# An adaLN transformer block on one core: modulation in the first units, x rows ahead in the queue, statistics and bank reads on ScalarE, half of the odd associative products on GpSimd

## The diff under test

Modulation: all nine steps are made in units 0 to 3 over three banks (the two of the projection and TP), and the correction for even rows is split into two steps, in units 10 and 11; the arithmetic on GB moves behind the expert pipeline. Loads: rows of x for window g+2 are asked for ahead of the weights, and the weights of seven early experts (eight before) are spread over windows 1 to 4; nine experts (eight before) are loaded after the loop. Statistics of both norms in the loop, and the reading of the projection's banks, go from VectorE to ScalarE, which sums with accum_out (sums_of_x2 and squares_of_x2, cut from the diff, do on xr what the two functions for x do); the gating and the addition on VectorE become two operations on a whole tile. In odd units the associative product of the odd rows goes from VectorE to GpSimd, with one more copy of the values on ScalarE. The last window's norm stays on VectorE. The diff, cut:

```diff
-        MOD_STEP = {0: (0, 1), 1: (2,), 2: (3,)}
-        MOD_TP = {6: 4, 7: 5, 8: 6, 9: 7, 11: 2 * B}
+        MOD_STEP = {0: (0, 1), 1: (2, 3), 2: (4, 5), 3: (6, 7, 2 * B)}
+        MOD_BANK = (WO, WO + 1, TP)
+        FIX_AT = (10, 11)
...
+            def next_rows(g):
+                sp.wait_ge(tp1_done, KT * g)
+                sp.dma_start(rows(xa[:, :, :]), x_v[:, g // NW, g % NW, :, :, :]).then_inc(xa_in, 16)
...
                     sp.dma_start(x2_w[:, (g - 1) // NW, (g - 1) % NW, :, :, :], rows(xr)).then_inc(x2_out, 16)
+                    if g + 2 < NG:
+                        next_rows(g + 2)
...
-                if g == 1:
-                    for e in range(E - LATE):
+                if 1 <= g <= 4:
+                    for e in range(2 * g - 2, min(2 * g, E - LATE)):
...
             def modulation_rows(i):
-                bank = WO + i % 2 if i < B else TP
-                if i < B:
-                    wait(pe, modr_copied, i - 1)
+                bank = MOD_BANK[i % 3]
+                wait(pe, modr_copied, i - 2)
...
             def project_out(u):
                 if cb == 0:
-                    wait(pe, x2_done, g)
+                    wait(pe, rows_read, g)
...
             def copy_odd_values(u):
+                wait(act, odd_a_done, (u - 1) // 2 if u % 2 else 0)
+                if u % 2:
+                    act.activation(v_odd[:, 1, 1, :], ps[:, V + 1, HW:WIN], ACT.Copy, scale=gcol[:, cb, 1:2])
...
             def trigs(u):
+                wait(act, odd_a_done, u // 2 if u % 2 else 0)
+                if cb == 3 and g + 1 < NG:
+                    act.wait_ge(var1a_done, g + 1)
...
+            def read_rows(g):
+                act.wait_ge(wo_done, CB * (g + 1))
+                wait(act, tp2_done, KT * g)
+                for q in range(Q):
+                    last = act.activation(xn2[:, q, :], ps[:, WO + q // 2, (q % 2) * D:(q % 2 + 1) * D], ACT.Copy,
+                                          scale=isq[:, (g % NW) * Q + q:(g % NW) * Q + q + 1])
+                last.then_inc(rows_read, 1)
+            def sums_of_x(g):
+                act.wait_ge(xa_in, 16 * (g + 1))
+                for q in range(Q):
+                    last = act.activation(xa[:, q, :], xa[:, q, :], ACT.Copy, accum_out=su1[:, 0, q:q + 1])
+                last.then_inc(sum1_done, 1)
+                neg_mean(su1, nm1, sum1_done, 2 * g - 1, sum1_done)
+            def squares_of_x(g, u):
+                act.wait_ge(sum1_done, 2 * g)
+                act.wait_ge(trig_done, u + 2)
+                for q in range(Q):
+                    wait(act, sq1_done, Q * (g - 1) + q)
+                    act.activation(a_t[:, (q % 2) * D:(q % 2 + 1) * D], xa[:, q, :], ACT.Square, bias=nm1[:, q:q + 1],
+                                   accum_out=su1[:, 1, q:q + 1]).then_inc(sq1_done, 1)
+                var_eps(su1, ve1, sq1_done, Q * g, var1a_done)
+...
+                carry_sums(u)
+                if cb == 0 and g + 1 < NG:
+                    sums_of_x(g + 1)
                 if cb == 1 and g + 1 < NG:
+                    squares_of_x(g + 1, u)
+                if cb == 3 and g + 1 < NG:
                     ln_apply(xa, xa, rs1, sh1, rstd1_done, 2 * (g + 2), xn_done)
+                if cb == 3 and g:
+                    read_rows(g - 1)
+                if cb == 4 and g:
+                    sums_of_x2(g - 1)
                 if cb == 5 and g:
+                    squares_of_x2(g - 1)
+                if cb == 6 and g:
                     ln_apply(xn2, xr, rs2, sh2, rstd2_done, 2 * g, h2n_done)
-                carry_sums(u)
...
+            def add_rows(g):
+                dve.wait_ge(rows_read, g + 1)
+                v.tensor_tensor(xn2, xn2, modr[:, b, GA, :].unsqueeze(1).to_broadcast([P, Q, D]), ALU.mult).then_inc(gated_rows, 1)
+                dve.wait_ge(gated_rows, g + 1)
+                dve.wait_ge(xr_in, 16 * (g + 1))
+                v.tensor_tensor(xr, xr, xn2, ALU.add).then_inc(x2_done, 1)
...
             def assoc_products(u):
-                v.scalar_tensor_tensor(odd_a, half(V + s, 1), gcol[:, cb, 1:2], trig[:, s, :, 0:HW],
-                                       ALU.mult, ALU.mult).then_inc(dassoc_done, 1)
+                if u % 2 == 0:
+                    last = v.scalar_tensor_tensor(odd_a[:, s, :, :], half(V + s, 1), gcol[:, cb, 1:2], trig[:, s, :, 0:HW],
+                                                  ALU.mult, ALU.mult)
+                last.then_inc(dassoc_done, 1)
...
-            MOD_WORK = {3: ((GA, 0),), 4: ((GA, 1),), 5: ((GA, 2),), 6: ((GA, 3),), 10: ((CB1, 0),),
-                        11: ((GB, 0),), 12: ((GB, 1),), 13: ((GB, 2),), 14: ((GB, 3),)}
+            MOD_WORK = {3: ((GA, 0),), 4: ((GA, 1),), 5: ((GA, 2),), 6: ((GA, 3),), 7: ((CB1, 0),)}
...
-                if cb == 4 and g:
-                    read_heads(g - 1)
...
                 if cb == 4 and g:
-                    wait(dve, x2_done, g)
-                    ln_sums(xr, g - 1, ln2_chain)
+                    add_rows(g - 1)
...
+            def odd_assoc_products(u):
+                pool.wait_ge(vcopy_done, u + 1)
+                pool.wait_ge(trig_done, u + 1)
+                wait(pool, sassoc_done, u - 1)
+                gp.tensor_tensor(odd_a[:, s, :, :], v_odd[:, 1, s, :].unsqueeze(1).to_broadcast([P, 2, HW]), trig[:, s, :, 0:HW],
+                                 ALU.mult).then_inc(odd_a_done, 1)
...
                 if u + 1 < NU:
                     odd_products(u + 1)
+                    if u % 2 == 0:
+                        odd_assoc_products(u + 1)
-                if cb == 0 and g + 1 < NG:
-                    rstd(var1_done, rs1, sh1, ve1, nm1, g + 2, rstd1_done)
-                if cb == 4 and g:
-                    rstd(var2_done, rs2, sh2, ve2, nm2, g, rstd2_done)
+                if cb == 2 and g + 1 < NG:
+                    rstd(var1a_done, g + 1, rs1, sh1, ve1, nm1, g + 2, rstd1_done)
+                if cb == 6 and g:
+                    rstd(var2a_done, g, rs2, sh2, ve2, nm2, g, rstd2_done)
```

More of the change, by code:

```diff
@@ L80, in adaln_block @@
         egu_v = egu[:, :].rearrange("p (e k n) -> p e k n", e=E, k=KT)
-        LATE = 8
+        LATE = 9
         late = egu[:, (E - LATE) * KT * 2 * EH:]
         hT = late[:, 0:2 * KT * WIN].rearrange("p (s k t) -> p s k t", s=2, k=KT)
-        odd_a = late[:, 4 * WIN:5 * WIN].rearrange("p (r i) -> p r i", r=2)
+        odd_a = late[:, 16 * WIN:18 * WIN].rearrange("p (s r i) -> p s r i", s=2, r=2)
         odd_p = late[:, 12 * WIN:14 * WIN].rearrange("p (s r i) -> p s r i", s=2, r=2)
-        v_odd = late[:, 5 * WIN:6 * WIN].rearrange("p (s i) -> p s i", s=2)
+        v_odd = late[:, 4 * WIN:6 * WIN].rearrange("p (k s i) -> p k s i", k=2, s=2)
         sums_p = late[:, 6 * WIN:8 * WIN].rearrange("p (s r i) -> p s r i", s=2, r=2)
@@ L89, in adaln_block @@
         xn2 = late[:, 14 * WIN:16 * WIN].rearrange("p (q d) -> p q d", q=Q)
-        assert 16 * WIN <= LATE * KT * 2 * EH
-        MODE = 0
-        EARLY = 8
+        assert 18 * WIN <= LATE * KT * 2 * EH
+        EARLY = 7
         TW = WIN + 1
-        early = egu[:, MODE * KT * 2 * EH:(MODE + EARLY) * KT * 2 * EH]
-        assert MODE + EARLY == E - LATE and KT * 6 * D + KT * B * P + 7 * TW <= EARLY * KT * 2 * EH
+        early = egu[:, 0:EARLY * KT * 2 * EH]
+        assert EARLY == E - LATE == 7 and KT * 6 * D + 7 * TW <= EARLY * KT * 2 * EH
         wmod = early[:, 0:KT * 6 * D].rearrange("p (k n) -> p k n", k=KT)
-        csb = early[:, KT * 6 * D:KT * 6 * D + KT * B * P].rearrange("p (k b m) -> p k b m", k=KT, b=B)
-        ang = early[:, KT * 6 * D + KT * B * P:KT * 6 * D + KT * B * P + 7 * TW]
+        ang = early[:, KT * 6 * D:KT * 6 * D + 7 * TW]
         trow, whole = ang[:, 0:TW], ang[:, TW:3 * TW].rearrange("p (s t) -> p s t", s=2)
@@ L138, in adaln_block @@
         h2 = rows_flat[:, 1, :, :]
+        csb = h2.rearrange("p q d -> p (q d)").rearrange("p (k b m) -> p k b m", k=KT, b=B)
         xgT_flat = sb("xgT", [P, KT * WIN])
@@ L160, in adaln_block @@
         sh2 = sb("shift2", [P, Q])
+        su1 = sb("sums1", [P, 2, Q])
+        su2 = sb("sums2", [P, 2, Q])
         rs1 = sb("rstd1", [P, Q])
@@ L263, in adaln_block @@
             "ident_done iota_done pc_chain silu_done csb_done modc_mm modr_mm modc_done modr_copied modr_done wk_scaled isq_done")
+        (gated_rows, rows_read, sum1_done, sq1_done, var1a_done, sum2_done, nm2_done, var2a_done) = S(
+            "gated_rows rows_read sum1_done sq1_done var1a_done sum2_done nm2_done var2a_done")
         (var1_done, rstd1_done, xn_done, tp1_done, hT_done, k_done, v_done, t_done, r_done, abs_done, trig_done, tcar_saved) = S(
@@ L325, in emptied @@
                 return wvT_done, what[1] + 1
-            if what[0] == "mod":
-                return modr_copied, what[1] + 1
-            return fix_done, 1
+            return fix_done, what[1] + 1
         def tp_uses(u):
@@ L339, in tp_uses @@
```

(97 more changed lines are left out.)

27 lines of the change are left out of this document (9 added, 18 removed).

## The program it belongs to

```python
mod = (silu(c) @ wmod).reshape(4, 6, 1, 256)
sa, ca, ga, sb, cb, gb = (mod[:, i] for i in range(6))
ga = (2 * (ga >= 0) - 1) * maximum(abs(ga), 0.25)      # gb alike
h = layernorm(x) * (1 + ca) + sa
k = exp(1j * 10 * (h @ Wk));  v = h @ Wv               # 1024 columns
rot = exp(1j * t * freqs);    k1 = k shifted by one row, first row 0
pos   = real(cumsum(v * rot) * conj(rot)) / sqrt(t + 1)
assoc = real(cumsum(v * conj(k1)) * k) / sqrt(t + 1)
x = x + ga * ((pos * gate0 + assoc * gate1) @ Wo)
h = layernorm(x) * (1 + cb) + sb
w, idx = top_k(softmax(h @ router_w), 2)               # with a capacity per expert
x = x + gb * sum over the two experts of w * ((silu(h @ gate_w) * (h @ up_w)) @ down_w)
```

## The kernel as it stood

| | |
|---|---|
| time, median of 3 (lowest to highest) | 923.75 us (921.38 to 928.25) |
| profiled execution: its time, its span | 919.88 us, 918.0 us |
| granted TensorE clock, mean | 0.894 of full speed |
| busy TensorE, VectorE, ScalarE, GpSimd | 711.9, 640.1, 410.2, 598.2 us |
| attention loop, routing, experts, sum (about) | to 555, to 620, to 895, to 918 us |

### One profiled run, no edit

One profiled execution on the slowest core, in us unless ns is written; L12 is line 12 of the kernel. 1 busy time (PEld: TensorE's weight loads), 2 busy tenths in 40 slices (PEclk: granted clock), 3 DMA queues, 4 the chain that ended last, 5 costly groups with the idle time before them and its releaser, 6 DMA issues.

```text
span 918.0 us, 11766 instructions
## 1 busy us (share of the span) xinstructions
PE 711.9 (78%) x2530; PEld 432.9 (47%) x2531; DVE 640.1 (70%) x1220; ACT 410.2 (45%) x1024; POOL 598.2 (65%) x668
## 2 busy tenths in 40 slices
PE   3786688758988889888899763138999999999900
PEld 2343355435655456554565552124665665555500
DVE  3698669969999999999999967992222222222258
ACT  3773443536845568445674411242333333333342
POOL 6675456847887878878778641245777777778610
PEclk9888999979999999999999885558999999999965
DMA  5543223854643746437464348802222222222287
GB/s 143 193 78 69 46 46 69 234 155 93 183 92 91 184 93 183 90 77 192 102 161 91 77 131 286 286 18 89 89 80 86 86 82 86 77 86 85 72 298 267
DMA packets 67613, 113.54 MB, mean 124 GB/s; under 512 B 8880, under 2 KB 46768, under 8 KB 67568
## 3 DMA queue, kind: packets, MB, share of 16 engines
q0 software_dynamic: 16656, 53.75, 26.1%
q1 hardware_dynamic: 48800, 59.27, 18.9%
q10 hardware_dynamic: 2112, 0.01, 0.1%
HBM read 48.66 MB, written 31.33 MB: 87 GB/s over the span
## 4 chain that ended last, share of the span: by engine, by line
PE 38%; DVE 19%; POOL 15%; issue 11%; DMA 10%; ACT 3%; SPq 2%; DVEq 1%; POOLq 0%; ACTq 0%
PE ps L708 16%; PE ps L724 7%; DMA position_heads<-egu 6%; POOL position_heads L1444 5%; PE ps L520 4%; POOL egu L1436 3%; PE ps L596 3%; POOL head_parts L1458 3%; PE ps L605 3%; DVE egu L1099 2%; PE ps L700 2%; PE ps L716 2%; DVE ps L1108 2%; DVE trig L1321 2%; SPq L419 2%
## 5 line engine op out<-in xcount | busy, mean ns | idle before, releaser
L596 PE MATMUL ps<-egu,attention_weights 128*128 128x512 f32 x256 | 133.5, 647 | 44.7 <-DVE turns L1059 43.4
L1444 POOL TENSOR_TENSOR position_heads<-egu,rotor_tables 128x1024 f32<-128x1024 f32 x64 | 139.6, 2181 | 43.8 <-DVE egu L1099 38.9
L520 PE MATMUL ps<-attention_weights,head_parts 128*128 128x256 f32 x512 | 134.7, 411 | 31.0 <-DVE xr_and_h L1052 25.2
L708 PE MATMUL ps<-egu,xgT 128*128 x316 | 152.5, 605 | 2.5 <-issue 1.1
L1368 DVE TENSOR_TENSOR head_parts<-head_parts,ps 128x256 f32<-128x256 f32 x79 | 33.3, 421 | 145.4 <-ACT head_parts L954 145.4
L605 PE MATMUL ps<-egu,attention_weights 128*128 128x512 f32 x256 | 128.8, 628 | 0.0
L520 PEld LDWEIGHTS ps<-attention_weights,head_parts 128*128 128x128 f32 x512 | 102.2, 208 | 51.1 <-DVE xr_and_h L1052 27.4
L1436 POOL TENSOR_TENSOR egu<-egu,rotor_tables 128x512 f32<-128x512 f32 x64 | 78.4, 1225 | 57.4 <-ACT egu L806 45.7
L1458 POOL TENSOR_TENSOR head_parts<-position_heads 128x512 f32<-128x512 f32 x63 | 96.6, 1534 | 16.5 <-DMA position_heads<-egu 16.5
L1552 POOL DMA_INDIRECT y_scratch<-xr_and_h,row_indices x79 | 78.7, 996 | 26.0 <-issue 20.8
L954 ACT ACTIVATE head_parts<-ps 128x256 f32<-128x256 f32 x79 | 30.3, 383 | 142.9 <-PE ps L708 142.9
(11 more groups left out here) (197 smaller groups left out, 1308.1 us busy)
## 6 DMA issues: line engine op xcount, KB each, us to landing
position_heads<-egu POOLq DMA_DIRECT2D x63, 512.0 KB, 4.6
y_scratch<-xgT SPq DMA_DIRECT2D x8, 1024.0 KB, 6.6
egu<-y_scratch SPq DMA_DIRECT2D x16, 512.0 KB, 7.9
xa<-in_L_attn_x_dram SPq DMA_DIRECT2D x8, 512.0 KB, 9.4
xr_and_h<-in_L_attn_x_dram SPq DMA_DIRECT2D x8, 512.0 KB, 4.4
x_scratch<-xr_and_h SPq DMA_DIRECT2D x8, 512.0 KB, 3.9
egu<-in_L_ffn_gate_w_dram SPq DMA_DIRECT2D x16, 256.0 KB, 6.5
egu<-in_L_ffn_up_w_dram SPq DMA_DIRECT2D x16, 256.0 KB, 6.9
```

Source lines behind the costliest of these rows:

```text
L520: last = nc.tensor.matmul(ps[:, WO + q // 2, (q % 2) * D:(q % 2 + 1) * D], mixed[:, u % 4, q * P:(q + 1) * P], wo[:, cb, :], start=(cb == ...
L596: last = nc.tensor.matmul(ps[:, U, :], wk[:, k, cb * P:(cb + 1) * P], hT[:, g % 2, k, :], start=(k == 0), stop=(k == KT - 1))
L708: last = nc.tensor.matmul(ps[:, 2 + (s - 1) % 2, :], xgT[:, k, (s - 1) % 4, :], egu_v[:, ds(e, 1), k, :], start=(k == 0), stop=(k == KT - 1))
L1444: gp.tensor_tensor(heads_p[:, s, :, :].rearrange("p r (par i) -> p r par i", par=2), sums_p[:, s, :, :].unsqueeze(2).to_broadcast([P, 2, 2 ...
```

## Timing with the edit

The edit cost 0.63% of the run time.

The changed kernel takes 930.31 us (median of 11 runs) where the kernel before takes 923.75: the ratio is 1.0063, 95% interval 1.0042 to 1.0083. A little slower, where 879 us was forecast. The profiled execution has a span of 928.9 us (918.0 before).

The account below looks back on a forecast made before the run. VectorE was taken to bound the steady part, GpSimd after the change. From 923.75 us, 20 for steady windows, 10 for early modulation and 15 for the second window were subtracted, giving 879 us, range 858 to 903.

Parts of the forecast that it names:

- The early part: Ahead of the steady windows: 10 us from modulation in the first units, 15 us from the second window's wait and modulation arithmetic.
- The first units: Fuller with modulation, they give back 3 to 5 us of what four units lose, about 3.5 us each, leaving 10 us.
- the old wait for rows of x: In the second window, a wait of 9.91 us goes; with the last modulation arithmetic, 15 us.
- the bound of the steady window: Steady windows of eight units: bound moves from VectorE to GpSimd, 58.1 us becomes 54, some 20 us over five windows.
- The other side: In the loop, in-order ScalarE falls behind, holding VectorE and TensorE: windows of 66 us, kernel 935 us; slower 0.08.
- The term for the bank reads: Per window on VectorE, two whole-tile operations replace eight bank reads, saving perhaps 0.6 us.
- GpSimd as the new bound: Steady window: four added products, 1231 ns each, bring GpSimd to 51.1 us, above VectorE's 49.5; with waits 54 us.
- The relief of VectorE: Per window, odd products 3.0, statistics 3.2, small operations about 1, bank reads perhaps 0.6 us leave VectorE, from 57.3 to 49.5.

Follow-up runs that it names:

- the early part alone: Kernel before plus only modulation in units 0 to 3, new load order, GB's arithmetic behind the expert pipeline, nine late experts: 891.64 us, ratio 0.9674.

## Looking back

### Why the prediction was wrong

The main cause: the change put the second norm into a chain of handovers with no slack (ScalarE's squares in unit 5 of a window, GpSimd's power and ScalarE's scaling in unit 6, TensorE's transposes in unit 7), and the wait that this made cost more than all that VectorE was relieved of. In the changed kernel TensorE waited seven times, 50.5 us in all, for rows that ScalarE had not scaled yet; in the kernel before it never did. With nothing but these transposes, and those that follow them in their bank, moved one unit later the wait fell to 9.9 us and the kernel took 893.75 us in place of 930.31. With nothing but GpSimd's power of the norm moved forward in its list the wait was 25.1 us and the time 905.57 us. With the odd product back on VectorE alone they were 39.4 and 917.14 us, and with that and the later transposes together there was no such wait, and the kernel took 882.99 us. Over these five kernels the time falls by as much as the wait, within 4 us.

- **The early part was forecast nearly right in its sum.** 10 us from modulation in the first units and 15 us from rows of x that arrive in time and the last modulation arithmetic make 25: the changed kernel is 27.4 us ahead at unit 21, and the early part alone takes 891.64 us against 922.56 us on the same chip, 30.9 us less. The split is not shown. The first units, which were to give 3 to 5 us back, gave back nothing (at unit 7 the changed kernel is 0.2 us ahead), and at unit 13, before the old wait for rows of x, the lead is 21.2 us already.
- **The step that failed is the bound of the steady window.** The prediction added busy time by engine (VectorE 49.5 us, GpSimd 51.1, ScalarE 46) and took 54 us for the larger sum and its waits. The window measures 64.8 us. The sums themselves came out not far off: scaled from the 66 us to one window, VectorE is busy for 52.6 us, GpSimd 51.7 and ScalarE 44.4. But busy times said nothing of the order: before, statistics stood in unit 4, scaling in unit 5, transposes in unit 7; after, squares in unit 5, power and scaling in unit 6, transposes still in unit 7. In the middle of the loop the scaled rows were ready 4.3 us before TensorE came to them in the kernel before, and TensorE waited 6.8 us for them in the changed one. The diff showed this; the sum had no term for it.
- **The other side was named with nearly the right size and half of the mechanism.** ScalarE, with its sums chained by waits, was to fall behind and hold VectorE and TensorE, with windows of 66 us and 935 us in all; it came to 64.8 and 930.31. A slower kernel was given a chance of 0.08. ScalarE's rows did hold TensorE, but its passes are not too long in themselves: moving only the transposes later, or only GpSimd's power forward, leaves all of them where they are and takes 25 to 37 us away. It is their place ahead of GpSimd's power and TensorE's transposes that costs.
- **The term for the bank reads had the wrong sign.** Two whole-tile operations were to save 0.6 us a window over eight small ones (3.1 us), with no row behind their price. They take 1.9 and 3.1 us in the timeline: each ends 1.09 us after the GpSimd instruction that ran when it started, and GpSimd's position product, which starts between them, takes 2.98 us in place of 2.18. With the transposes later and the eight small reads back on VectorE, which also takes four copies off ScalarE, the kernel took 887.38 us, about 1% less than with the transposes later alone.
- **GpSimd as the new bound** is not what the runs show: with its four products a window given back to VectorE the changed kernel took 917.14 us, far above the 892 to 902 expected of a bound by GpSimd, and TensorE still waited 39.4 us for the second norm. That wait is 11.1 us shorter, and the kernel 13: one of the four products stands ahead of the norm's power in GpSimd's list. How much of this belongs to the products and how much to the copies that ScalarE makes for them is not shown.
- **The relief of VectorE gave nothing as the change was put together.** The early part alone, with all statistics, reads and products on VectorE, takes 891.64 us; all of the change with the transposes one unit later takes 893.75 us. With the transposes later and the odd product back on VectorE, but statistics and bank reads on ScalarE, it is 882.99 us: this part of the relief is worth about 1% once the wait is gone.

Not settled: the change made a second wait of this kind, 23.2 us in all ahead of the first norm's transposes, that neither the kernel before nor the early part alone has; no run moved these transposes by themselves. With the second norm's transposes later, the unit of cb 7 still takes 8.0 to 9.4 us where it took 6.3 to 6.4 before; 6.5 to 7.9 remain with the odd product back as well. The part behind the loop is 4.0 us longer in the changed kernel (397.6 against 393.6 us from the last turns to the end of the span); no run was made for that.

### What to carry to other kernels

Before work moves from a full engine to idle ones, write down, for each value, the unit in which it is made and the unit in which an in-order engine asks for it. Here a handover over three engines within about one unit, asked for in the next, stopped the whole loop though every engine had time to spare, and moving the consumer by one unit was worth 36.6 us. And a relieved engine gives time only if what it waits for is early too: look at the waits that a lighter bound will expose, not at the next largest sum.

### What the runs showed of the hardware

Two VectorE operations on 128x1024 float32 with both inputs in SBUF, a product and a sum, ended 1.09 us after the end of the GpSimd instruction that ran when they started (1.08 to 1.10 in the other windows), and took 1.91 and 3.08 us. In the one window in which no GpSimd instruction ran when the product started, it took 1.23 us; products of the same size with one input in PSUM take 1.21 to 1.23 us everywhere in the loop. GpSimd's own product, begun while VectorE's ran, ended 2.03 us after that one and took 2.98 us, where it takes 2.18 otherwise. The Trainium skill, page "SBUF — State Buffer", section "Who interferes with whom", states that a VectorE instruction with two SBUF inputs contends with a GpSimd instruction that reads SBUF, over a shared port that one holds for its whole instruction. The trace agrees: each of the three ends a nearly fixed time after the other engine's instruction (1.09, 2.03 and 1.09 us).

A wait costs TensorE more than the wait. Granted clock around the long unit of the kernel after:

```profile
346.00:352.40 6.40, 0.00 (x0) 0.00 (x0) 5.06 (x8) 3.81 (x12) 5.41 (x6) 0.81 0.08 16
352.40:357.00 4.60, 4.51 (x13) 3.79 (x14) 0.00 (x0) 2.40 (x6) 2.52 (x2) 0.53 0.98 227
357.00:380.00 23.00, 23.00 (x82) 14.29 (x81) 19.58 (x28) 17.00 (x49) 18.28 (x14) 1.00 0.60 156
```

After 6.8 us without a matmul the clock stands at 0.53, close to the lower of its two levels (1.2 of 2.4 GHz), for the next 4.6 us. There four transposes take 1.08 us and the eight matmuls of the projection 3.56 us; at 360 us, with the clock at 1.00, the same take 0.60 and 1.89 us. That is about 2 us more behind this wait.

A summing pass of ScalarE over 256 columns is two instructions, of 0.40 us and, for the read of the sum, 0.19 us. They overlap: in the timeline the passes start 0.40 us apart, and the next pass starts 0.09 us after the read. So sixteen of them a window cost ScalarE about 1.5 us for the reads (an estimate, 16 times 0.09), less than the sum of their durations.
